# Graph attention taken by halves of the target nodes, with the first half's node tiles normalised, transposed, split and stored inside the second half

## The chip, the cores and the metric

The kernel runs on one core of a Trainium2 chip. The metric is the device time of one execution in microseconds (us), the median of several runs. The engines are named as in the profile: PE is the Tensor engine's multiplications, PEld its weight loads, DVE the Vector engine, ACT the Scalar engine, POOL GpSimd, SP the queue from which nearly all transfers are issued.

## The reference

Four layers on 1250 nodes of 1024 features and 20000 edges; each adds its result to `x`. Only the first two matter here: graph attention with four heads, and a feed-forward layer (`rails`) that starts from the normalised rows.

```python
# attention, on h = layernorm(x)
z = einsum('ni,hif->nhf', h, W)                    # 4 heads of 256 features
e = leaky_relu(el[src] + er[dst], 0.2)
alpha = softmax of e over the edges of each dst
x = x + segment_sum(alpha[:, :, None] * z[src], dst).reshape(N, 1024)
# rails, on xr = layernorm(x) as 64 rails of 16 features
y = einsum('btri,hrij->bthrj', xr, rail_maker)
u = gelu(einsum('bthrj,hrkj->bthrk', y, rail_up_proj))
x = x + u.reshape(b, t, -1) @ w_cproj.T            # 16384 -> 1024
# then a graph convolution and a mixture of experts, both untouched
```

## The kernel before

The nodes lie in ten tiles of 125 rows; `X` (ten tiles of 125 x 1024, f32) stays in SBUF. The stages run one after the other, each in a block of its own with one instruction stream for each engine and semaphores between them: `opening`, `attention`, `rails`, `graph_layer`, `experts`. Engines take their streams strictly in the order written, so the order written is the schedule.

**`attention`.** The edge weights are a dense matrix of counts, so the sum over edges is a matrix product. `body` (line 644) lists 80 steps `(h, half, s)`: head, half of the target nodes (five tiles, 625 columns), tile of source nodes. Ten steps with one head and half make a group `g`. For step `m`:

- ACT writes `low` (line 734) and, after DVE's `argument(m)` (line 660), takes the exponential (line 741).
- DVE's `weigh(m)` (line 668) multiplies by the counts into one of four `wt` buffers (`DEEP = 4`), so it waits until PE has done step `m - 4` (semaphore `used`).
- PE (line 759) multiplies the step's five target tiles `d` into five of the eight PSUM banks, `(5 g + d) % 8`.

In iteration `m` of its loop DVE does `argument(m)`, then `weigh(m - 1)`. Three iterations after a group's last step it does `take(g)` (lines 679, 683, 689): the ten steps' sums of five tiles are divided and added to `X`. The next group's first step reuses two banks of the group before last and then those of the last group: PE waits, for tile `d` of group `g`, until `5 g + d - 7` tiles are taken. That lets tiles 0 to 2 of a group start before the take of the group in front, but not tiles 3 and 4. `pair_stats` (line 697) gives the statistics of 512 finished columns. After the loop come the last take, the last statistics, and `rstd`.

**`rails`, its head.** For each of the ten tiles: DVE normalises (line 1151), PE transposes eight blocks of 128 columns (`turn`, line 1456), ACT rounds to f16 (`x_hi`, line 989), DVE takes the rest (`x_lo`, line 1156), SP stores both parts to DRAM in `xt_d` (lines 880 and 882). PE's first useful work, `hidden("a11", ...)` (line 1471), needs the first half's rows read back from `xt_d` (`x_half(0)`, line 893) and a weight tile (`comb_load`, line 888); its three pieces pass ACT's `gelu` (line 1014) and `a_hi` (line 1024). The projection's first multiplications (line 1486) also need a projection weight: SP loads four 1 MB quarters `b11`, `b12`, `b22`, `b21` at the stage's start (line 875); ACT sums the absolute values of `b12` and `b11` (`w_sum`, line 999), POOL spreads the top, DVE makes a scale (`scale_of`), ACT writes the high part (`w_hi`, line 1039), DVE the low part (`w_lo`, line 1228). ACT's stream mixes `x_hi` of tiles 0 to 8 with three `w_sum`, then `w_hi`. The projection then runs as 7 products for each of 16 units.

Of the kernel before, what the change touches and what calls it, by code (L numbers as in the profile page):

```python
# [15 lines left out]
DIM = 1024  # L16
# [512 lines left out]
def attention(nc, X, ident, ct, cnt, z_d, el, er, deg, dis, stat_parts, spare, mean_var, std, rstd, eps):  # L529
# [6 lines left out]
    BANKS = 8  # L536
    with ExitStack() as ctx:
# [99 lines left out]
        spare = cnt[:].rearrange("p t d -> p (t d)").bitcast(F32)  # L637
        pieces = [spare[:, k * HALF:(k + 1) * HALF] for k in range(6 + DEEP)]
# [4 lines left out]
        ps_o = c.ps("ps_o", [P, BANKS, BANK])  # L643
        body = [(h, half, s) for h in range(HEADS) for half in range(2) for s in range(TILES)]
# [5 lines left out]

        with nc.Block() as block:

            @block.vector
            def _(dve):
                def argument(m):
# [15 lines left out]
                def take(g):  # L671
                    h, half = g // 2, g % 2
# [19 lines left out]
                def pair_stats(g, d):  # L692
# [3 lines left out]
                    t, i = (g % 2) * HALF_T + d, g // 4  # L696
                    nc.vector.bn_stats(stat_parts[:, t, i, :], X[:, t, i * BANK:(i + 1) * BANK]).then_inc(parts_set, 1)

                for m in range(STEPS + 1):
# [7 lines left out]
                    for g in (2, 3, 6):  # L707
# [3 lines left out]
                def layer_of(lo, hi):  # L711
                    for t in range(lo, hi):
                        ag = nc.vector.bn_aggr(mean_var[:, t, :], stat_parts[:, t, :, :])
                    ag.then_inc(layer_set, 1)

                dve.wait_ge(parts_set, 3 * HALF_T)
                layer_of(0, HALF_T)
# [5 lines left out]
                dve.wait_ge(std_set, 1)  # L723
                nc.vector.reciprocal(rstd[:], std[:]).then_inc(rstd_set, 1)
                dve.wait_ge(rstd_set, 1)

            @block.scalar
            def _(act):
                for m in range(STEPS + 1):
# [12 lines left out]
                act.wait_ge(layer_set, 1)  # L742
                nc.scalar.activation(std[:, 0:HALF_T], mean_var[:, 0:HALF_T, 1], ACT.Sqrt, bias=eps[:])
# [4 lines left out]
            def _(pe):  # L748
                pe.wait_ge(ones_set, 1)
                for m, (h, half, s) in enumerate(body):  # L750
                    g = m // TILES
                    if half == 0 and s == 0:
# [8 lines left out]
                    mm.then_inc(used, 1)  # L761


def rails(nc, X, mean_var, rstd, ident, combs, scales, cproj, stat_parts, w_land, row, next_scales, w_next, bias, std, eps, rooms, xt_d):
# [24 lines left out]
    with ExitStack() as ctx:  # L789
# [45 lines left out]
        def turn_bank(t):  # L835

            return 2 * (t % 4) if t < HALF_T else 2 * ((t - HALF_T) % 2)
# [29 lines left out]
        with nc.Block() as block:  # L867

            @block.sync
            def _(sp):  # L870
# [7 lines left out]
                def x_store(t):  # L878
                    sp.wait_ge(xt_hi_set, t + 1)
                    sp.dma_start(xt_d[0, :, t], stage[t % STAGES]["hi"].rearrange("p o f -> p (o f)")).then_inc(stored[t % STAGES], 16)  # L880
                    sp.wait_ge(xt_lo_set, t + 1)
# [74 lines left out]
            def _(pool):  # L956
# [8 lines left out]
                for k in range(STAGES):  # L965
                    pool.wait_ge(stored[k], 32 * TILES // STAGES)
                pool.wait_ge(xt_turned, TILES)
# [16 lines left out]
            def _(act):  # L984
                def x_hi(t):
                    act.wait_ge(xt_turned, t + 1)
                    if t >= STAGES:
                        act.wait_ge(stored[t % STAGES], 32)
# [152 lines left out]
            def _(dve):  # L1141
# [6 lines left out]
                def normalise(t):  # L1148
                    if t >= 2:
                        dve.wait_ge(xt_turned, t - 1)  # L1150
# [3 lines left out]
                def x_lo(t):  # L1154
                    dve.wait_ge(xt_hi_set, t + 1)
# [168 lines left out]
                normalise(0)  # L1324
                normalise(1)
                for t in range(TILES - 1):
# [3 lines left out]
                    if t == 7:  # L1330
                        scale_of(0, 0)
                w_lo(0, 0, 0)
                x_lo(TILES - 1)
                a_lo(0, 0, 0, 0)
                t3(0)
                a_lo(0, 0, 0, 1)
                scale_of(1, 0)
                dve.wait_ge(xn_set, TILES)
# [107 lines left out]
            def _(pe):  # L1446
                pe.sem_inc(acc_sum, 10)

                def turn(t):
                    pe.wait_ge(xn_set, t + 1)  # L1450
                    if t == 4:
# [1043 lines left out]
```

## Time and profile before

| | us |
|---|---|
| median of 3 runs | 2688.07 |
| lowest and highest run | 2685.19, 2688.26 |
| the profiled execution's own time | 2684.76 |
| its span in the trace | 2683.0 |

In the profiled execution PE is busy for 2550.5 us (95% of the span), DVE 1910.7 (71%), ACT 1121.0 (42%), POOL 130.7 (5%). The trace's clock starts with the span. The attention loop lies at 382.9 to 558.6 us, the head of `rails` from 566.7 us on.

### The profile page before, as it was taken

The numbers are of one execution on the slowest core, as the hardware profiler recorded it, in microseconds if no ns is written. First come the engines' busy times: TensorE is split into PE (matmuls) and PEld (weight loads), VectorE is DVE, ScalarE is ACT, GpSimd is POOL, SyncE is SP. The second block draws the span as 40 slices with busy tenths as digits, with TensorE's granted clock in tenths as the row PEclk, the third lists the DMA queues.
The fourth block names the chain that finished last, engine by engine and source line by source line (L and its number), as shares of the span: only waits on it lengthen the run. The fifth ranks groups of instructions, "written<-read, shape, count | busy, mean of one in ns | idle before, by whom it ended". The sixth has DMA issues, their size and how long they took to land. (4 is left out here: it accounts for less than half of the span.)

```text
span 2683.0 us, 33764 instructions
## 1 busy us (share of the span) xinstructions
PE 2550.5 (95%) x12352; PEld 1696.2 (63%) x12352; DVE 1910.7 (71%) x2386; ACT 1121.0 (42%) x1165; POOL 130.7 (5%) x149
## 2 busy tenths in 40 slices
PE   8999549969999999999999999999999999999998
PEld 5555348856666666666666666666666566577776
DVE  6776678879878887987887888798788643454111
ACT  3211256645554555455455455545544212221111
POOL 0000000000000000000000000000000000000222
PEclk9999769979999999999999999999999999999999
DMA  5200400043222223213222222322331002115996
GB/s 163 61 27 30 97 0 1 1 148 75 66 65 70 62 54 92 55 38 93 70 60 56 73 58 55 92 54 49 82 102 48 0 15 62 19 60 189 329 335 194
DMA packets 172696, 214.67 MB, mean 80 GB/s; under 512 B 66522, under 2 KB 116316, under 8 KB 172554
## 3 DMA queue, kind: packets, MB, share of 16 engines
q1 hardware_dynamic: 162694, 194.06, 26.8%
q0 software_dynamic: 4928, 10.25, 1.5%
q10 hardware_dynamic: 4932, 8.30, 0.9%
q8 instruction: 108, 1.77, 0.3%
q14 instruction: 34, 0.28, 0.0%
HBM read 183.48 MB, written 32.52 MB: 81 GB/s over the span
## 5 line engine op out<-in xcount | busy, mean ns | idle before, releaser
L1486 PE MATMUL rails_ps<-keep_own_w1g,rails_hid_hi 128*125 128x512 f16 x2120 | 632.5, 380 | 3.0 <-DVE rails_hid_lo L1220 3.0
L1486 PE MATMUL rails_ps<-keep_own_w,rails_hid_hi 128*125 128x512 f16 x2080 | 618.9, 379 | 3.1 <-issue 2.2
L1486 PE MATMUL rails_ps<-keep_own_w1g,rails_hid_lo 128*125 128x512 f16 x1060 | 402.5, 380 | 0.0
L1486 PE MATMUL rails_ps<-keep_own_w,rails_hid_lo 128*125 128x512 f16 x1040 | 394.2, 379 | 0.0
L1486 PEld LDWEIGHTS rails_ps<-keep_own_w1g,rails_hid_hi 128*125 128x125 f16 x2120 | 285.6, 137 | 157.9 <-issue 4.7
L1486 PEld LDWEIGHTS rails_ps<-keep_own_w,rails_hid_hi 128*125 128x125 f16 x2080 | 279.3, 136 | 155.9 <-DVE keep_X L1274 3.1
L1024 ACT ACTIVATE rails_hid_hi<-rails_raw_a,keep_scale_hidden 128x1000 f16<-128x1000 f32 x210 | 274.7, 1334 | 210.8 <-DVE rails_raw_a L1239 91.8
L1220 DVE SCALAR_TENSOR_TENSOR rails_hid_lo<-rails_raw_a,keep_scale_hidden,rails_hid_hi 128x1000 f16<-128x1000 f32 x210 | 312.0, 1515 | 38.9 <-ACT rails_hid_hi L1024 38.8
L1014 ACT ACTIVATE rails_raw_a<-rails_ps,keep_scale_gelu 128x1000 f32<-128x1000 f32 (+1 forms) x192 | 181.7, 951 | 326.5 <-PE rails_ps L1471 323.2
L1274 DVE SCALAR_TENSOR_TENSOR keep_X<-rails_ps,rails_out_scale,keep_X 125x1024 f32<-125x1024 f32 x180 | 198.6, 1103 | 134.6 <-PE rails_ps L1486 134.6
L1486 PEld LDWEIGHTS rails_ps<-keep_own_w1g,rails_hid_lo 128*125 128x125 f16 x1060 | 145.1, 137 | 84.6 <-issue 0.8
L1486 PEld LDWEIGHTS rails_ps<-keep_own_w,rails_hid_lo 128*125 128x125 f16 x1040 | 142.0, 137 | 82.5
L759 PE MATMUL att_ps_o<-att_zh,counts_room 125*125 125x257 f32 x800 | 175.6, 383 | 6.2 <-DVE counts_room L668 6.2
L999 ACT ACTIVATE rails_raw_a<-carried_w_land 128x2048 f32<-128x2048 f32 x64 | 121.7, 1902 | 138.9 <-DMA carried_w_land<-cproj 138.9
L759 PEld LDWEIGHTS att_ps_o<-att_zh,counts_room 125*125 125x125 f32 x800 | 150.5, 189 | 31.2 <-issue 6.4
L1274 DVE SCALAR_TENSOR_TENSOR rails_acc<-rails_ps,rails_out_scale,rails_acc 125x1024 f32<-125x1024 f32 x135 | 147.9, 1101 | 30.1 <-PE rails_ps L1486 29.8
L305 DVE TENSOR_SCALAR open_hot_src<-open_iota_h,open_src_f 125x1250 f16<-125x1250 f16 x196 | 106.2, 542 | 73.4 <-PE open_ps_count L442 68.9
L417 PE MATMUL open_ps_z<-open_wz,open_xt 128*125 128x512 f32 x320 | 141.4, 595 | 1.1 <-ACT open_xt L474 1.1
L960 POOL PARTITION_ALL_REDUCE rails_tops<-rails_sums x64 | 51.3, 801 | 1672.0 <-ACT rails_raw_a L999 1672.0
L1228 DVE SCALAR_TENSOR_TENSOR keep_own_w1g<-carried_w_land,rails_w_scale,keep_own_w1g 128x2048 f16<-128x2048 f32 x53 | 124.1, 2342 | 0.7 <-ACT keep_own_w1g L1039 0.7
L1228 DVE SCALAR_TENSOR_TENSOR keep_own_w<-carried_w_land,rails_w_scale,keep_own_w 128x2048 f16<-128x2048 f32 x52 | 121.8, 2342 | 0.0
L442 PE MATMUL open_ps_count<-open_hot_src,open_hot_dst 125*125 125x512 f16 (+1 forms) x588 | 114.7, 350 | 0.0
(381 smaller groups left out, 3494.1 us busy)
## 6 DMA issues: line engine op xcount, KB each, us to landing
carried_w_land<-cproj SPq DMA_DIRECT2D x79, 1024.0 KB
ffn_w<-W SPq DMA_DIRECT2D x51, 1024.0 KB, 12.7
rails_xs<-xt_d SPq DMA_DIRECT2D x124, 78.1 KB, 5.3
xt_d<-rails_acc SPq DMA_DIRECT2D x20, 250.0 KB
keep_X<-x SPq DMA_DIRECT2D x10, 448.0 KB
z_d<-open_z SPq DMA_DIRECT2D x10, 448.0 KB
att_zh<-z_d SPq DMA_DIRECT2D x4, 1120.0 KB
xn_d<-ffn_xn SPq DMA_DIRECT2D x10, 448.0 KB
```

The costliest lines, as they stand in the source:

```text
L305: nc.vector.tensor_scalar(hot_src[k][:], iota_h[:], src_f[:, bass.ds((first + g) * GROUP + k, 1)], None, ALU.is_equal)
L417: mm = nc.tensor.matmul(ps_z[:, half, :], xt[t % 2][:, k, :], wz[:, k, half * BANK:(half + 1) * BANK], start=(k == 0), stop=(k == KT - 1))
L442: mm = nc.tensor.matmul(ps_count[:, a:b], hot_dst[k][:], hot_src[k][:, a:b], start=False, stop=False)
L759: mm = nc.tensor.matmul(ps_o[:, bank(g, d), 0:ZW], wt[m % DEEP][:, d * P:(d + 1) * P], zh[:, h, s, :], start=(s == 0), stop=(s == TILES - 1))
L960: nc.gpsimd.partition_all_reduce(tops[:, TOP[name]:TOP[name] + 1], sums[:, TOP[name]:TOP[name] + 1], 128, bass.bass_isa.ReduceOp.max).then ...
L999: nc.scalar.activation(junk, b_of[name], ACT.Abs, accum_out=sums[:, k:k + 1]).then_inc(summed, 1)
L1014: nc.scalar.activation(to, source, ACT.Gelu, scale=scales["gelu"][:, 0:1]).then_inc(gelu_set[name], 1)
L1024: nc.scalar.activation(hid[(q + b) % 2]["hi"][:, :, PIECES[piece]], raw[SOURCE_A[q]][:, :, PIECES[piece]], ACT.Copy, scale=scales["hidden" ...
L1220: nc.vector.scalar_tensor_tensor(part["lo"][:, :, PIECES[piece]], raw[SOURCE_A[q]][:, :, PIECES[piece]], scales["hidden"][:, 0:1], part["h ...
L1228: nc.vector.scalar_tensor_tensor(part["lo"], b_of[SOURCE_W[q]], w_scale[:, k:k + 1].bitcast(F32), part["hi"], ALU.mult, ALU.subtract).then ...
L1274: nc.vector.scalar_tensor_tensor(to, ps[0:P, a:b, :], out_scale[0:P, k:k + 1], to, ALU.mult, ALU.add).then_inc(acc_used, 1)
L1486: mm = nc.tensor.matmul(ps[0:P, t, :], hid[(q + b) % 2][l][:, k, t * P:(t + 1) * P], w[(q + b) % 2][r][:, k, :], start=(k == 0 and i == 0) ...
```

## The change

`attention` takes the half as its outer loop and the head inside it, so group `g` is head `g % 4` of half `g // 4`, and the first five tiles of `X` are final after group 3. Their statistics, `rstd` and a scaled copy `rstd_up` are made in iterations 49 to 51 (a square root between the exponentials of ACT). In the second half each of the five tiles is normalised by DVE (iterations 52, 54, 60, 62, 70), transposed by PE after steps 54, 56, 64, 66 and 74 into the two banks that the next group will use, rounded and split by ACT and DVE three iterations later (now in two pieces of 128 x 500), and stored by SP. `rails` then turns only tiles 5 to 9. SP issues `x_half(0)` and `comb_load` first and the four weight quarters after them; ACT's and DVE's head is reordered.

```diff
+    TURN_STEP = {54: 0, 56: 1, 64: 2, 66: 3, 74: 4}
-        body = [(h, half, s) for h in range(HEADS) for half in range(2) for s in range(TILES)]
+        body = [(h, half, s) for half in range(2) for h in range(HEADS) for s in range(TILES)]
+        def turned(t, a):
+            g = list(TURN_STEP)[t] // TILES
+            return ps_all[:, bank(g, HALF_T + a), 0:4 * P].rearrange("p (b f) -> p b f", f=P)
+            @block.sync
+                for t in range(HALF_T):
+                    for i, (n, done) in enumerate((("hi", xt_hi_set), ("lo", xt_lo_set))):
+                        sp.wait_ge(done, 2 * t + 2)
+                        sp.dma_start(xt_d[i, :, t], stage[t % 2][n]...).then_inc(stored[t % 2], 16)
...
+                def normalise(t):
+                    if t >= 2:
+                        dve.wait_ge(xt_turned, t - 1)
+                    nc.vector.tensor_scalar(xn[t % 2], X[:, t, :], mean_var[:, t, 0:1], rstd_up[:, t:t + 1], ...)
+                def x_lo(t):
+                    for a in range(2):
+                        dve.wait_ge(xt_hi_set, 2 * t + a + 1)
+                        nc.vector.tensor_tensor(stage[t % 2]["lo"][:, 4 * a:4 * a + 4, :], turned(t, a), ...)
...
-                    for g in (2, 3, 6):
+                    for g in (1, 3, 5):
...
+                    if m == 49:
+                        dve.wait_ge(parts_set, 2 * HALF_T)
+                        layer_of(0, HALF_T)
+                    if m == 51:
+                        first_rstd()
+                    if m in (52, 54, 60, 62, 70):
+                        normalise((52, 54, 60, 62, 70).index(m))
+                    if m - 3 in TURN_STEP:
+                        x_lo(TURN_STEP[m - 3])
...
             def _(act):
+                def x_hi(t):
+                    act.wait_ge(xt_turned, t + 1)
+                    if t >= 2:
+                        act.wait_ge(stored[t % 2], 32 * (t // 2))
+                    for a in range(2):
+                        nc.scalar.copy(stage[t % 2]["hi"][:, 4 * a:4 * a + 4, :], turned(t, a)).then_inc(xt_hi_set, 1)
...
+                    if m == 50:
+                        act.wait_ge(layer_set, 1)
+                        nc.scalar.activation(std[:, 0:HALF_T], mean_var[:, 0:HALF_T, 1], ACT.Sqrt, bias=eps[:]).then_inc(std_set, 1)
+                    if m - 3 in TURN_STEP:
+                        x_hi(TURN_STEP[m - 3])
...
             def _(pe):
+                def turn(t, g):
+                    pe.wait_ge(xn_set, t + 1)
+                    pe.wait_ge(taken, g * HALF_T)
+                    if t >= 1:
+                        pe.wait_ge(xt_lo_set, 2 * t)
+                    for k in range(KT):
+                        mm = nc.tensor.transpose(turned(t, k // 4)[:, k % 4, :], xn[t % 2][:, k * 128:(k + 1) * 128], ...)
+                    mm.then_inc(xt_turned, 1)
...
                 for m, (h, half, s) in enumerate(body):
+                    if m in (60, 70):
+                        pe.wait_ge(xt_lo_set, (8 if m == 70 else 4))
...
                     mm.then_inc(used, 1)
+                    if m in TURN_STEP:
+                        turn(TURN_STEP[m], g)
--- rails, SP
+                x_half(0, first_in)
+                comb_load(0, 0, 0, first_in)
                 for name in ("b11", "b12", "b22", "b21"):
                     w_load(name, 0)
-                comb_load(0, 0, 0, first_in)
                 comb_load(1, 0, 1)
-                for t in range(HALF_T):
+                for t in range(HALF_T, TILES):
                     x_store(t)
                 for k in range(STAGES):
                     sp.wait_ge(stored[k], 32)
-                x_half(0, first_in)
-                for t in range(HALF_T, TILES):
-                    x_store(t)
-                for k in range(STAGES):
-                    sp.wait_ge(stored[k], 32 * TILES // STAGES)
                 x_half(1, xs_in[0])
--- rails, ACT
-                for t in range(TILES - 1):
-                    x_hi(t)
-                    if t == 3:
-                        w_sum("b12", 0, "a12", None)
-                    if t == 5:
-                        w_sum("b11", 0, "a12", None)
-                    if t == 7:
-                        w_sum("b22", 0, "a12", None)
+                x_hi(5)
+                x_hi(6)
+                gelu("a11", 0, 0, None, None)
+                x_hi(7)
+                w_sum("b12", 0, "a12", None)
+                w_sum("b11", 0, "a12", None)
+                gelu("a11", 1, 0, None, None)
+                x_hi(8)
+                gelu("a11", 2, 0, None, None)
+                x_hi(9)
+                a_hi(0, 0, 0, 0)
                 w_hi(0, 0, 0)
-                gelu("a11", 0, 0, None, None)
-                gelu("a11", 1, 0, None, None)
-                x_hi(TILES - 1)
-                a_hi(0, 0, 0, 0)
-                gelu("a11", 2, 0, None, None)
                 a_hi(0, 0, 0, 1)
+                w_sum("b22", 0, "a12", None)
                 w_hi(0, 1, 0)
--- rails, PE
-                for t in range(TILES - 1):
-                    turn(t)
+                turn(5)
+                turn(6)
                 pe.wait_ge(first_in, 128)
                 hidden("a11", 0, None, 0)
                 hidden("a11", 1, None, 0)
-                turn(TILES - 1)
+                turn(7)
+                turn(8)
                 hidden("a11", 2, None, 0)
+                turn(9)
```

DVE's head of `rails` now normalises tiles 5 and 6, then for tiles 5 to 9 does `x_lo` and the normalisation two tiles on, with `scale_of(0, 0)` after tile 8; then `a_lo` of the first piece, `w_lo`, `a_lo` of the second piece and `t3`.

## Rows read from the trace of the kernel before

**Rows 1.** Windows by stage: busy time of each engine (instructions), clock share, DMA share, GB/s.

```profile
core 0: us, PE busy (x) PEld busy (x) DVE busy (x) ACT busy (x) POOL busy (x), PEclk, DMA share, GB/s
382.90:558.60 175.70, 175.63 (x800) 150.42 (x800) 146.68 (x235) 112.65 (x158) 0.00 (x0) 0.99 0.00 1
566.70:600.00 33.30, 20.83 (x92) 17.05 (x93) 23.54 (x30) 22.75 (x24) 1.08 (x3) 0.50 0.85 291
600.00:605.00 5.00, 4.99 (x13) 2.72 (x14) 4.93 (x7) 1.68 (x2) 4.18 (x1) 0.52 0.36 69
614.60:616.50 1.90, 0.06 (x2) 0.03 (x2) 1.79 (x2) 1.90 (x3) 0.00 (x0) 1.00 0.05 14
616.50:2683.00 2066.50, 2033.68 (x10056) 1341.16 (x10056) 1455.11 (x1357) 875.06 (x809) 103.76 (x117) 0.99 0.32 86
```

**Rows 2.** Timeline of the attention loop around a take: start, duration, engine, line.

```profile
512.96 0.81 DVE L668 SCALAR_TENSOR_TENSOR counts_room<-counts_room 125x625 f32<-125x625 f32 x1 [0.58 <-PE att_ps_o L759]
...
515.13 0.16 DVE L679 TENSOR_SCALAR att_total<-att_ps_o 125x5 f32<-125x5 f32 x1 [1.36 <-PE att_ps_o L759]
...
515.55 2.05 DVE L689 SCALAR_TENSOR_TENSOR keep_X<-att_ps_o,att_inv,keep_X 125x256 f32<-125x256 f32 x5
517.51 0.86 DVE L660 SCALAR_TENSOR_TENSOR counts_room<-att_row_a,keep_el,counts_room 125x625 f32<-125x625 f32 x1
...
519.01 0.86 DVE L660 SCALAR_TENSOR_TENSOR counts_room<-att_row_a,keep_el,counts_room 125x625 f32<-125x625 f32 x1
```

**Rows 3.** Timeline of PE in the last stage: one tile's turn among multiplications.

```profile
2397.78 1.02 PE L2305 MATMUL ffn_ps_t<-keep_ident,ffn_xn 125*128 125x125 f32 x8
2398.64 0.28 PE L2318 MATMUL ffn_ps_a<-keep_own_w1g,ffn_xt 128*125 128x264 f16 x1
```

**Rows 4.** Groups of instructions by line and shape (busy us, mean ns, idle before).

```profile
L1730 DVE TENSOR_TENSOR graph_xt_lo<-graph_ps_x,graph_xt_hi 128x500 f16<-128x500 f32 x20 | 12.6, 670 | 6.1 <-ACT graph_xt_hi L1672 6.0
L1672 ACT CAST graph_xt_hi<-graph_ps_x 128x500 f16<-128x500 f32 x20 | 10.4, 569 | 21.7 <-PE graph_ps_x L1896 21.7
L989 ACT CAST rails_acc<-rails_ps 128x1000 f16<-128x1000 f32 x10 | 9.9, 991 | 10.4 <-PE rails_ps L1456 10.4
L1151 DVE TENSOR_SCALAR rails_acc<-keep_X,keep_mean_var,rails_rstd_up 125x1024 f32<-125x1024 f32 x10 | 8.0, 804 | 0.1
```

**Rows 5.** Timeline of ACT at the end of the attention loop.

```profile
551.42 1.28 ACT L743 ACT_TABLE_LOAD   x1
```

**Rows 6.** Timeline of the head of rails (SPq rows are issues).

```profile
566.71 2.82 SPq L875 DMA_DIRECT2D carried_w_land<-cproj  x4
...
573.93 1.22 SPq L888 DMA_DIRECT2D rails_cm<-keep_comb_hi  x2
...
577.71 1.92 ACT L999 ACTIVATE rails_raw_a<-carried_w_land 128x2048 f32<-128x2048 f32 x1
...
589.26 1.76 SPq L893 DMA_DIRECT2D rails_xs<-xt_d  x4
...
592.70 1.43 PE L1471 MATMUL rails_ps<-rails_xs,rails_cm 128*128 128x250 f16 x8 [0.72 <-DMA rails_xs<-xt_d]
592.91 2.00 ACT L1039 ACTIVATE keep_own_w1g<-carried_w_land,rails_w_scale 128x2048 f16<-128x2048 f32 x1
...
594.82 1.65 ACT L1014 ACTIVATE rails_raw_a<-rails_ps,keep_scale_gelu 128x1000 f32<-128x1000 f32 x2
594.95 2.35 DVE L1228 SCALAR_TENSOR_TENSOR keep_own_w1g<-carried_w_land,rails_w_scale,keep_own_w1g 128x2048 f16<-128x2048 f32 x1 [0.70 <-ACT keep_own_w1g L1039]
...
597.22 1.16 ACT L1024 ACTIVATE rails_hid_hi<-rails_raw_a,keep_scale_hidden 128x1000 f16<-128x1000 f32 x1
...
600.01 1.08 PE L1486 MATMUL rails_ps<-keep_own_w1g,rails_hid_hi 128*125 128x512 f16 x2 [3.03 <-DVE rails_hid_lo L1220]
```

**Rows 7.** Timeline of PE after the first product.

```profile
616.48 0.60 PE L1471 MATMUL rails_ps<-rails_xs,rails_cm 128*128 128x250 f16 x4 [1.84 <-ACT rails_raw_a L1014]
```

**Rows 8.** Windows: DMA rate while the weight quarters stream.

```profile
572.00:574.00 2.00, 0.97 (x5) 0.97 (x6) 2.00 (x4) 0.69 (x1) 0.00 (x0) 0.50 1.04 398
```

More of the change, by code:

```diff
@@ L526, in _, with attention @@
                                              ACT.Copy, scale=up_scale[:, 0:1].bitcast(F32)).then_inc(hi_set, 1)
-def attention(nc, X, ident, ct, cnt, z_d, el, er, deg, dis, stat_parts, spare, mean_var, std, rstd, eps):
+def attention(nc, X, ident, ct, cnt, z_d, el, er, deg, dis, stat_parts, spare, mean_var, std, rstd, eps, xt_d):
     HALF_T = TILES // 2
@@ L634, in _ @@
                         spread(HEADS + 2 * h + 1, col_b, h)
-        spare = cnt[:].rearrange("p t d -> p (t d)").bitcast(F32)
-        pieces = [spare[:, k * HALF:(k + 1) * HALF] for k in range(6 + DEEP)]
+        xn = [spare[1][0:P, k * DIM:(k + 1) * DIM] for k in range(2)]
+        stage = [{n: spare[0][:, (2 * k + i) * 500:(2 * k + i + 1) * 500].bitcast(F16).rearrange("p (o f) -> p o f", o=KT)
+                  for i, n in enumerate(("hi", "lo"))} for k in range(2)]
+        rstd_up = c.sb("rstd_up", [P, HALF_T], F32)
+        rstd_up_set, xn_set, xt_turned = c.sem("rstd_up_set"), c.sem("xn_set"), c.sem("xt_turned")
+        xt_hi_set, xt_lo_set, stored = c.sem("xt_hi_set"), c.sem("xt_lo_set"), [c.sem(f"xt_stored{k}") for k in range(2)]
+        pool_of = cnt[:].rearrange("p t d -> p (t d)").bitcast(F32)
+        pieces = [pool_of[:, k * HALF:(k + 1) * HALF] for k in range(6 + DEEP)]
         low, arg, wexp, wt = pieces[0:2], pieces[2:4], pieces[4:6], pieces[6:6 + DEEP]
@@ L671, in take @@
                 def take(g):
-                    h, half = g // 2, g % 2
+                    h, half = g % HEADS, g // HEADS
                     dve.wait_ge(used, (g + 1) * TILES)
@@ L695, in pair_stats, with layer_of @@
                         dve.wait_ge(taken, HALF_T * (g + 1))
-                    t, i = (g % 2) * HALF_T + d, g // 4
+                    t, i = (g // HEADS) * HALF_T + d, g % HEADS // 2
                     nc.vector.bn_stats(stat_parts[:, t, i, :], X[:, t, i * BANK:(i + 1) * BANK]).then_inc(parts_set, 1)
+                def layer_of(lo, hi):
+                    for t in range(lo, hi):
+                        ag = nc.vector.bn_aggr(mean_var[:, t, :], stat_parts[:, t, :, :])
+                    ag.then_inc(layer_set, 1)
                 for m in range(STEPS + 1):
@@ L835, in turn_bank @@
         def turn_bank(t):
-            return 2 * (t % 4) if t < HALF_T else 2 * ((t - HALF_T) % 2)
+            return 2 * ((t - HALF_T) % 2)
         def turned(t):
@@ L1323, in _ @@
                 nc.vector.memset(next_peaks[:], 0.0).then_inc(next_blank, 1)
-                normalise(0)
-                normalise(1)
-                for t in range(TILES - 1):
+                normalise(5)
+                normalise(6)
+                for t in range(HALF_T, TILES):
                     x_lo(t)
@@ L1329, in _ @@
                         normalise(t + 2)
-                    if t == 7:
+                    if t == 8:
                         scale_of(0, 0)
+                a_lo(0, 0, 0, 0)
                 w_lo(0, 0, 0)
-                x_lo(TILES - 1)
-                a_lo(0, 0, 0, 0)
+                a_lo(0, 0, 0, 1)
                 t3(0)
-                a_lo(0, 0, 0, 1)
                 scale_of(1, 0)
-                dve.wait_ge(xn_set, TILES)
+                dve.wait_ge(xn_set, HALF_T)
                 nc.vector.tensor_tensor(quarter_of(0, 1), quarter_of(0, 1), quarter_of(1, 1), ALU.subtract)
@@ L1503, in hidden_first @@
                         hidden("a22", 2, ("a21", 0), 0)
-                for t in range(TILES - 1):
-                    turn(t)
+                turn(5)
+                turn(6)
                 pe.wait_ge(first_in, 128)
@@ L2447, in program @@
             opening(nc, ident, room, counts, ct, cnt, deg, indeg, X_all, x, W0, a_l, a_r, z_d, el, er, src, dst, maker, up, combs, scales, spare, eps)
-            attention(nc, X, ident, ct, cnt, z_d, el, er, deg, dis, stat_parts, spare, mean_var, std, rstd, eps)
+            attention(nc, X, ident, ct, cnt, z_d, el, er, deg, dis, stat_parts, spare, mean_var, std, rstd, eps, xt_d)
         recycle(nc)
```

60 lines of the change are left out of this document (32 added, 28 removed).

## The prediction

> **What bounds the kernel now.** I first cut the span into stages with the windows view. In the attention loop PE is busy for 175.63 of 175.70 us at clock share 0.99, and from 616.5 us to the end for 2033.68 of 2066.50 [rows 1]. So both stretches last as long as PE's work, and whatever happens before 616.5 us moves the rest as a block. Between them, in the head of `rails`, PE works 20.83 of 33.3 us at half clock and no engine is full: a chain sets the end there. The timeline around a take gives the loop's beat: DVE's last weighing before it waits for PE's step 58 (512.96) and the take for step 59 (515.13), so a step is 2.17 us; two `argument` starts behind the take are 1.50 us apart (517.51, 519.01), which is DVE's own pace when it has lost time [rows 2]. DVE therefore regains 0.67 us a step. The head's timeline shows what the first projection (600.01) came after: `b12` summed (577.71), the high part (592.91), the low part (594.95 to 597.30), then the tail of tile 9 on DVE [rows 6].
>
> **The loop: turns.** Half outside or head outside costs PE the same 80 steps; all heads' `z` are loaded in both. Added to PE are five turns of eight transposes. Among other work at full clock one takes 2398.64 - 2397.78 = 0.86 us [rows 3], five 4.3 us. Nothing hides them, since PE never idles there.
>
> **The loop: waits.** ACT's `x_hi` and DVE's `x_lo` now wait for the turn; behind them in order stand ACT's next exponential and DVE's next weighings and the next take. ACT needs 2 x 0.57 us, DVE 0.67 for the second piece [rows 4], with hand-overs about 2.0 us after a turn's end. DVE reaches `x_lo(0)` (iteration 57, after weighing step 56) long before PE ends step 54 and stands still. After the turn of step 54 PE still has steps 55 and 56 ready, 4.3 us, while DVE weighs step 57 by about 3.5 us: no wait. The second turn follows at once, after step 56; call its end T. PE then does steps 57 to 59 (6.5 us) and tiles 0 to 2 of step 60 (1.3 us), until T + 7.8; tile 3 wants the first tile of `take(5)`. DVE before that take: `x_lo(1)` until T + 2.0, four iterations of 1.50 for steps 59 to 62, two normalisations of 0.80 [rows 4], so the take begins at T + 9.6, and its first tile stands 0.83 us later (515.13 to 515.55 + 2.05 / 5) [rows 2]: T + 10.4. PE waits 2.6 us. Before, the take began as step 59 ended, its first tile stood 0.8 us on and PE wanted it 1.3 us on: no wait. At step 70 there is one normalisation instead of two: 1.8 us. After the turn of step 74 there is no further take in the loop. The loop grows by 4.3 + 2.6 + 1.8 = 8.7 us. Bounds: 4.3 if DVE is never late; 12 if each iteration behind a turn takes 1.9 us instead of 1.50 (eight iterations, 0.4 more each).
>
> **The square root among the exponentials.** A table load takes 1.28 us on ACT [rows 5]; two of them and the 0.3 us root delay the exponential of step 50 by 2.9 us, `rstd` and the first normalisation add 1.35 on DVE. Cover up to `take(4)`: two iterations regain 1.33, DVE's 1.36 us idle before a take [rows 2], and 0.47 us by which a take may slip (1.3 - 0.83). If ACT had no lead, PE would wait 1.1 us at step 50; ACT is busy 112.65 of 175.70 us [rows 1], so it has a lead, and I take 0. If the cover were gone it would be 4.3 us. The Trainium skill, "ScalarE: Activation LUTs", section "What ACT_TABLE_LOAD costs", counts a drain beside each load, 2.66 us for a switch, and its next section advises all exponentials first, then all roots, which speaks against this edit. The trace agrees with 1.28 us for the load alone; by the page's figure the sum would be some 1 us higher with a lead of 2.7 us (an estimate from that page). The five stores from the loop cost nothing: DMA share is 0.00 there [rows 1], and SP has nothing else to do.
>
> **The head.** Five turns leave it, but its end is a chain through ACT. SP issues `x_half(0)` (1.76 us) and four `comb_load` (0.61 each) before the weights, so these start at 566.71 + 4.20 = 570.9 instead of 566.7. The four read-backs were usable 3.4 us after the first issue (589.26 to 592.70), 1.7 after the last [rows 6]. So `hidden` starts near 572.6, ends near 574.0 (1.43), the turn of tile 7 at half clock near 575.8, its `x_hi` near 577.0. The quarters flow at 398 GB/s [rows 8], 2.6 us for each MB: `b12`, second in line, is there at 570.9 + 1.7 + 5.3 = 577.9, later than that `x_hi`, and sets the start. From there ACT's new order: two `w_sum` 3.84, `gelu` 0.83, `x_hi(8)` 0.99, a narrower `gelu` up to 0.83, `x_hi(9)` 0.99, `a_hi` 1.16, and from `w_hi`'s start to `w_lo`'s end 4.39 (592.91 to 597.30): 13.0 us [rows 4, 6]. First multiplication at 590.9 instead of 600.0: 9.1 us saved. Bounds: 10.0 if `b12` is early and `x_hi(7)` sets the start; 7.2 if the transfers go at the head's mean of 291 GB/s [rows 1].
>
> At nothing I take three things. `w_sum(b22)` (1.92) now stands on ACT behind the second `a_hi`, and POOL's fill of `acc` behind it: both are covered by the first product tile, which keeps PE busy some 5 us at clock 0.52 [rows 1]; without that cover 1.9 us. The second half's read-back waits for the last store: `x_lo(9)` ends near 586.6, store and read-back take 3.4 each as above, 593.4, and PE wants it at 596. The chain from the first multiplication to 616.48, where PE last waits for ACT [rows 7], keeps its instructions and order, so the saving passes through it whole.
>
> **Sum.** +8.7 - 9.1 = -0.4 us. The profiled execution took 2684.76 us (span 2683.0), 3.3 below the median of 2688.07; on the median's scale that is 2687.7. A difference under 0.2% (5.4 us) is about what a measurement of this kernel cannot tell from none.
>
> **The rivals.**
> - *Faster, DVE is not late.* If the normalisations and `x_lo` slip into DVE's idle time, the two waits of 4.4 us vanish, and with `b12` early (0.9 more) the sum is -5.7: 2682.4. For it: DVE is busy only 146.68 of 175.70 us. Against: that idle time lies while it stands at `x_lo`, not before the takes. 0.19.
> - *Slower, the weights come late.* Every us by which `b12` lands after 577.9 is a us on the first projection, since ACT stands at its `w_sum` with `x_hi(8)` and all that follows queued behind. It decides from 583.7 on (2693.5). For it: SP's 4.2 us of issues ahead, small packets of 250 bytes. Against: even at 291 GB/s it lands at 579.8. 0.10.
> - *PE's clock falls in the new waits.* After the head's pauses the first 5 us of products ran at 0.52 [rows 1], some 2.4 us lost; twice, 4.8 more gives 2692.5. Against: the 1.9 us wait at 614.6 left the clock at 1.00. 0.08.
> - *The square root is not covered*: +1.1, 2688.8. The Trainium skill's rule on batching roots, above, is this case. 0.05.
> - *The two sides cancel*, 2685 to 2691: 0.58.
>
> **Chances and range.** The last three are within 0.2%, but late weights, a clock fall or an uncovered root can add up, for which I move 0.05 to slower: faster 0.19, same 0.66, slower 0.15. The range holds the cancelling case, the faster rival nearly to its end and the clock's fall: 2682 to 2693.
>
> **What would show it.** In the loop PE should idle twice, 2 to 3 us each, in steps 60 and 70, released by a take (line of `keep_X`), and five groups of eight transposes of 0.9 us; the loop some 184 us long. ACT should show two table loads near step 50 with PE unbroken. In the head the first projection should stand some 24 us after the first issue instead of 33.3, with `w_sum(b12)` waiting for its transfer, and the same 16.5 us to PE's last wait. No idle time at steps 60 and 70, or a `b12` several us later, would make the prediction wrong.

## The result and the profile after

| | before | after |
|---|---|---|
| median of 8 runs, us | 2685.59 | 2694.03 |
| lowest and highest | 2684.57, 2688.26 | 2691.98, 2694.59 |
| profiled execution, us (span) | 2684.76 (2683.0) | 2691.98 (2690.3) |

The changed kernel takes 1.0028 times as long, 95% interval [1.0017, 1.0039]: slower by 0.28%, and outside the predicted range of 2682 to 2693 us. Between the two profiled executions the difference is 7.2 us, and I account for that; the 1.2 us by which the medians differ more (8.4) stand in no trace.

The windows view of after, by stage, answers to [rows 1].

```profile
core 0: us, PE busy (x) PEld busy (x) DVE busy (x) ACT busy (x) POOL busy (x), PEclk, DMA share, GB/s
382.90:573.30 190.40, 183.97 (x840) 156.82 (x840) 156.31 (x252) 119.58 (x170) 0.00 (x0) 0.97 0.04 14
581.40:607.70 26.30, 9.65 (x53) 8.53 (x53) 13.89 (x20) 18.31 (x18) 0.74 (x2) 0.63 0.80 273
523.00:526.00 3.00, 3.00 (x8) 2.33 (x9) 3.00 (x7) 0.85 (x2) 0.00 (x0) 0.50 0.00 0
551.00:554.00 3.00, 3.00 (x9) 2.34 (x9) 3.00 (x6) 1.60 (x3) 0.00 (x0) 0.55 0.00 0
623.80:2690.00 2066.20, 2034.33 (x10056) 1341.34 (x10056) 1455.68 (x1357) 876.67 (x809) 103.87 (x117) 0.99 0.32 86
```

The stretch from PE's last wait on is as long as before (2066.20 against 2066.50), so all of the difference arises ahead of it. The loop takes 190.4 us instead of 175.7, and PE is no longer full in it: 183.97 busy. In the two windows of 3 us the granted clock (PEclk) is 0.50 and 0.55, that is at or near 1.2 GHz, half of the full 2.4, while PE is busy throughout.

PE's timeline in the second half's loop of after shows where.

```profile
496.74 9.80 PE L829 MATMUL att_ps_o<-att_zh,counts_room 125*125 125x257 f32 x44 [1.98 <-DVE keep_X L730]
506.38 1.02 PE L814 MATMUL att_ps_o<-keep_ident,keep_own_w 125*128 125x125 f32 x8
507.23 4.50 PE L829 MATMUL att_ps_o<-att_zh,counts_room 125*125 125x257 f32 x20
...
522.83 11.49 PE L829 MATMUL att_ps_o<-att_zh,counts_room 125*125 125x257 f32 x44 [2.44 <-DVE keep_X L730]
...
550.00 11.49 PE L829 MATMUL att_ps_o<-att_zh,counts_room 125*125 125x257 f32 x44 [1.83 <-DVE keep_X L730]
```

One turn takes 507.23 - 506.38 = 0.85 us. PE waits for a take three times, at steps 50, 60 and 70: 1.98 + 2.44 + 1.83 = 6.25 us. And the same 44 multiplications last 9.80 us behind the first wait but 11.49 behind the second and the third: that is the clock, 1.69 us each time.

The head of `rails` in after, from its timeline (SPq rows are issues), answers to [rows 6] and [rows 7].

```profile
581.42 1.76 SPq L965 DMA_DIRECT2D rails_xs<-xt_d  x4
...
585.78 2.60 SPq L947 DMA_DIRECT2D carried_w_land<-cproj  x4
...
587.04 1.43 PE L1533 MATMUL rails_ps<-rails_xs,rails_cm 128*128 128x250 f16 x8 [0.68 <-DMA rails_cm<-early_comb_lo]
...
594.86 1.91 ACT L1065 ACTIVATE rails_raw_a<-carried_w_land 128x2048 f32<-128x2048 f32 x1 [3.69 <-DMA carried_w_land<-cproj]
...
607.70 1.08 PE L1548 MATMUL rails_ps<-keep_own_w1g,rails_hid_hi 128*125 128x512 f16 x2 [13.45 <-DVE keep_own_w1g L1293]
...
623.81 0.60 PE L1533 MATMUL rails_ps<-rails_xs,rails_cm 128*128 128x250 f16 x4 [1.85 <-ACT rails_raw_a L1080]
```

I count the head from its first issue, H (566.71 before, 581.42 after: 14.7 later). The first projection stands at H + 26.3 instead of H + 33.3, a saving of 7.0; PE's last wait ends at H + 42.4 instead of H + 49.8, 7.4. The sum: +14.7 - 7.4 = +7.3 us, the span's difference. Of the 14.7, five turns are 4.25, the three waits 6.25, the clock 3.4; some 0.8 remain. About 0.5 of that is how idle time is counted: the loop starts a multiplication every 0.217 us (20 of them in the 4.34 us from 507.23 on), yet each is shown some 0.38 us long, so from start to start each wait is 0.16 us longer than the idle time shown. The other 0.3 I can't assign.

### The profile page after: what moved, and what is told of

Its sections match the earlier page's. It is cut to its first block and busy times, and to the rows that moved or that the text cites. A ratio compares the mean times of both kernels' runs of the same rounds, so it can differ in the third digit from the quotient of the medians.

```text
span 2690.3 us, 33779 instructions
## 1 busy us (share of the span) xinstructions
PE 2548.0 (95%) x12352; PEld 1694.2 (63%) x12352; DVE 1911.2 (71%) x2393; ACT 1125.0 (42%) x1172; POOL 131.2 (5%) x149
## 5 line engine op out<-in xcount | busy, mean ns | idle before, releaser
L1548 PE MATMUL rails_ps<-keep_own_w1g,rails_hid_hi 128*125 128x512 f16 x2120 | 632.1, 380 | 13.4 <-DVE keep_own_w1g L1293 13.4
L1285 DVE SCALAR_TENSOR_TENSOR rails_hid_lo<-rails_raw_a,keep_scale_hidden,rails_hid_hi 128x1000 f16<-128x1000 f32 x210 | 312.3, 1517 | 39.6 <-ACT rails_hid_hi L1090 39.4
```

The source lines that it names most:

```text
L1285: nc.vector.scalar_tensor_tensor(part["lo"][:, :, PIECES[piece]], raw[SOURCE_A[q]][:, :, PIECES[piece]], scales["hidden"][:, 0:1], part["h ...
L1548: mm = nc.tensor.matmul(ps[0:P, t, :], hid[(q + b) % 2][l][:, k, t * P:(t + 1) * P], w[(q + b) % 2][r][:, k, :], start=(k == 0 and i == 0) ...
```

## Experiments

In the figures below a ratio is to the kernel before on the same chip. "Waits" are PE's for `keep_X` in the loop. On three of the chips used below the kernel before has medians of 2685.98, 2686.32 and 2686.79 us, so a difference between the medians of two experiments is good to about 1 us; what a wait or a turn costs is read from the traces.

**The order alone.** The old kernel with the half as outer loop, and nothing else of the change.

```diff
-        body = [(h, half, s) for h in range(HEADS) for half in range(2) for s in range(TILES)]
+        body = [(h, half, s) for half in range(2) for h in range(HEADS) for s in range(TILES)]
...
-                    for g in (2, 3, 6):
+                    for g in (1, 3, 5):
```

> Only the order of the 80 steps is changed (half of the target nodes outside, head inside), with the statistics that follow it; all ten tiles are turned in the head of rails as before. Theory (the loss comes from turns, PE's three waits for a take and two falls of PE's clock, none of which this kernel has): the loop lasts 175.7 us as before, PE waits for takes 0.2 us at a time, and the time is that of before, 2685.6 within 1.5 us. Rival (the order itself costs): the loop is some us longer and the time 2688 to 2692.

2686.12 us, ratio 1.0002 [0.9993, 1.0011]; the head starts at 567.01. The order costs nothing that this run shows; the loss is in what was put into the second half.

**The split two iterations later.** After, with ACT's `x_hi` and DVE's `x_lo` five iterations behind the turn instead of three.

```diff
-                    if m - 3 in TURN_STEP:
+                    if m - 5 in TURN_STEP:
```

> The changed kernel with ACT's and DVE's splitting of a turned tile five loop iterations after the turn's step instead of three, so that both reach it when the turn is just done and do not stand still. Theory (DVE is late at the takes because it stood still at the split, and the clock falls because of PE's waits): the waits at steps 60 and 70 (2.44 and 1.83 us) vanish, the clock stays at 1.00 from step 51 to the end of the loop, the loop shrinks from 190.3 to some 182 us and the time falls by 8 us to 2686. Rival A (the clock falls because of the transposes): waits gone, clock still falls near steps 60 and 70, time 2690. Rival B (DVE is late for its own work, not for standing still): the waits stay within 1 us of what they are, time 2693 to 2694.

2686.35 us, ratio 1.0001 [0.9992, 1.0010], 7.7 below after. PE's timeline of this kernel:

```profile
496.34 9.80 PE L829 MATMUL att_ps_o<-att_zh,counts_room 125*125 125x257 f32 x44 [1.97 <-DVE keep_X L730]
505.98 1.02 PE L814 MATMUL att_ps_o<-keep_ident,keep_own_w 125*128 125x125 f32 x8
...
512.02 17.51 PE L829 MATMUL att_ps_o<-att_zh,counts_room 125*125 125x257 f32 x80
...
535.42 17.61 PE L829 MATMUL att_ps_o<-att_zh,counts_room 125*125 125x257 f32 x80
```

All five turns are there, the waits at steps 60 and 70 are gone, and with them both falls of the clock. So DVE standing still for the turn made these waits, and the transposes themselves don't lower the clock. The wait at step 50 remains.

**No square root in the loop.**

```diff
-nc.scalar.activation(std[:, 0:HALF_T], mean_var[:, 0:HALF_T, 1], ACT.Sqrt, bias=eps[:]).then_inc(std_set, 1)
+nc.scalar.activation(std[:, 0:HALF_T], mean_var[:, 0:HALF_T, 1], ACT.Identity, bias=eps[:]).then_inc(std_set, 1)
```

> The changed kernel with the first half's square root replaced by an identity on ACT, so no table is loaded inside the loop (the first half's tiles are then scaled by one over the variance: part of the computation is left out). Theory (two table loads make DVE late at the take before step 50): the 1.98 us wait at step 50 vanishes, all else stays, time 2692. Rival (the statistics and the reciprocals on DVE make it late): the wait stays above 1 us and the time at 2693 to 2694.

2688.97 us, ratio 1.0012 [1.0003, 1.0021], 5 below after where 2 were expected. The wait at step 50 is gone, so the root made it. Another 1.69 us came from the clock, in PE's timeline of this kernel:

```profile
523.11 9.80 PE L829 MATMUL att_ps_o<-att_zh,counts_room 125*125 125x257 f32 x44 [2.44 <-DVE keep_X L730]
...
548.60 11.49 PE L829 MATMUL att_ps_o<-att_zh,counts_room 125*125 125x257 f32 x44 [1.83 <-DVE keep_X L730]
```

The wait at step 60 is as long as in after, yet the clock didn't fall behind it; behind the shorter one at step 70 it did. From the loop's first multiplication to the head's first issue this trace is 3.6 us shorter than that of after (194.9 instead of 198.5), which is the one wait and the one fall; the rest of the 5 us is not seen in it.

**Waits without turns.** The order-only kernel, with five idle DVE operations (0.8 us each) ahead of two takes; nothing is transposed in the loop.

```diff
+                        if g in (5, 6):
+                            for k in range(5):
...
+                                nc.vector.tensor_scalar(idle_out, X[:, 0, :], X[:, 0, 0:1], X[:, 0, 1:2], ...)
                         take(g)
```

> The kernel of the first experiment (order only, no turn in the loop) with five idle DVE operations of 0.8 us ahead of the takes of groups 5 and 6, so that PE waits in steps 60 and 70 although it transposes nothing. Theory (PE's clock falls because of its waits): two waits of 2.0 to 2.6 us, after at least one of them PE's clock falls to 0.50 for some 3 us and the loop loses 2 us more; time 2690.5 to 2694.5. Rival (the fall needs the transposes): the same waits, clock 1.00 throughout, time 2690.5 at most.

2693.29 us, ratio 1.0024 [1.0015, 1.0033]: waits of 2.37 and 2.48 us cost 7.2 us against the order-only kernel (7.0 by the traces, from the loop's first multiplication to the head's first issue). Its windows behind the first wait and around the second:

```profile
521.00:525.00 4.00, 3.99 (x11) 3.18 (x12) 4.00 (x8) 1.43 (x2) 0.00 (x0) 0.59 0.00 0
547.00:551.00 4.00, 3.87 (x18) 3.33 (x19) 4.00 (x9) 1.48 (x3) 0.00 (x0) 1.00 0.00 0
```

The clock falls behind waits alone, with no transpose near; here behind the one at step 60 and not behind the longer one at step 70.

**The changed kernel again, and the one without a root again.**

> The changed kernel once more, unaltered. Theory: PE's three waits come at the same places with the same lengths (1.98, 2.44, 1.83 within 0.1), the granted clock falls behind the ones at steps 60 and 70 again, and the pieces of 44 matmuls behind them last 11.49 us. Rival: the fall is a matter of chance in each execution: one of the two pieces or both last 9.80 us, at the same waits.

2692.73 us; waits 1.97, 2.44, 1.83, the pieces behind them 9.80, 11.49, 11.49.

> e3_no_root once more, unaltered (the root is left out). Theory: what the engine did before a wait decides whether the granted clock falls behind it, so the same waits give the same falls: the piece behind step 60 (wait 2.44) lasts 9.80 us and the piece behind step 70 (wait 1.83) 11.49, as before. Rival: each fall is a matter of chance: the piece behind step 60 lasts 11.49 us this time, or that behind step 70 9.80.

2689.82 us; again 9.80 behind the 2.44 at step 60 and 11.49 behind the 1.83 at step 70. Each kernel repeated its own pattern, two executions of the one and three of the other (the next experiment has the same loop), so chance that differs from execution to execution is an unlikely cause.

**`b12` first.** After, with the first two weight quarters exchanged.

```diff
-                for name in ("b11", "b12", "b22", "b21"):
+                for name in ("b12", "b11", "b22", "b21"):
```

> The changed kernel with the first two projection weight quarters loaded in the other order, b12 before b11. Theory (ACT stands 3.7 us for b12, which lands late, and everything in the head follows its sum): the sum of b12 starts some 2.5 us earlier, the first projection follows 2 us earlier in the head (24.2 us after the first issue instead of 26.3), time 2692. Rival (another link sets the first projection, such as ACT's own sequence or b11 landing last): less than 0.7 us.

2692.14 us, ratio 1.0025 [1.0014, 1.0035]. The ratio alone can't tell this from after (1.0028), so the gain is read from the trace. The head starts at 582.40; ACT's and PE's timeline:

```profile
593.06 1.91 ACT L1065 ACTIVATE rails_raw_a<-carried_w_land 128x2048 f32<-128x2048 f32 x1 [0.91 <-DMA carried_w_land<-cproj]
...
606.49 1.08 PE L1548 MATMUL rails_ps<-keep_own_w1g,rails_hid_hi 128*125 128x512 f16 x2 [11.26 <-DVE keep_own_w1g L1293]
...
612.11 0.82 PE L1533 MATMUL rails_ps<-rails_xs,rails_cm 128*128 128x250 f16 x8 [1.37 <-DMA rails_xs<-xt_d]
```

The first projection stands at H + 24.1, 2.2 us earlier than in after: `b12`'s landing set the head, as the prediction's chain has it. But PE now waits 1.37 us for the read-back of the second half, and its last wait ends at H + 41.2 (623.63), only 1.2 us earlier.

**Later split, `b12` first, and ACT's head reordered** (`x_hi(8)` ahead of the sums, the second and third `gelu` behind `w_hi`).

```diff
                 x_hi(7)
+                x_hi(8)
                 w_sum("b12", 0, "a12", None)
                 w_sum("b11", 0, "a12", None)
-                gelu("a11", 1, 0, None, None)
-                x_hi(8)
-                gelu("a11", 2, 0, None, None)
                 x_hi(9)
                 a_hi(0, 0, 0, 0)
                 w_hi(0, 0, 0)
+                gelu("a11", 1, 0, None, None)
+                gelu("a11", 2, 0, None, None)
```

> The changed kernel with the split five iterations after the turn, b12 loaded before b11, and ACT's head in another order: x_hi(8) ahead of the two sums, the second and third gelu behind w_hi. Theory (in the head everything from the sum of b11 to the low part of the weight is one chain on ACT, and taking 2.5 us of other work out of it moves the first projection by as much): first projection some 22 us after the head's first issue instead of 24.1 with b12 first alone, time 2686.35 - 2 - 2 = 2682.4, faster than before by 0.1%. Rival (the split of the last tiles or the transfers bind there): the second 2 us don't come, 2684.4.

2687.30 us, ratio 1.0006 [0.9997, 1.0015]: a miss, though its first step held. The timeline, with the head's start at 573.29:

```profile
594.78 1.09 PE L1548 MATMUL rails_ps<-keep_own_w1g,rails_hid_hi 128*125 128x512 f16 x2 [9.99 <-DVE keep_own_w1g L1293]
...
599.66 1.76 SPq L965 DMA_DIRECT2D rails_xs<-xt_d  x4
...
602.96 1.43 PE L1533 MATMUL rails_ps<-rails_xs,rails_cm 128*128 128x250 f16 x8 [3.83 <-DMA rails_xs<-xt_d]
...
617.04 0.60 PE L1533 MATMUL rails_ps<-rails_xs,rails_cm 128*128 128x250 f16 x4 [1.84 <-ACT rails_raw_a L1080]
```

The first projection came at H + 21.5, but the read-back of the second half is issued only at H + 26.4, and PE's last wait ends at H + 43.8, no earlier than with the later split alone (615.99 with H at 572.94: H + 43.1). The gain went into that wait.

**The same with the root on POOL.** The root of the first half as a bit guess and four Newton steps in 18 small operations.

```diff
-                        nc.scalar.activation(std[:, 0:HALF_T], mean_var[:, 0:HALF_T, 1], ACT.Sqrt, bias=eps[:]).then_inc(std_set, 1)
...
+                            ins = nc.gpsimd.tensor_tensor(product[0][:], y, y, ALU.mult)
+                            ins = nc.gpsimd.tensor_tensor(product[1][:], product[0][:], var[:], ALU.mult)
+                            ins = nc.gpsimd.tensor_scalar(product[2][:], product[1][:], -0.5, 1.5, ALU.mult, ALU.add)
+                            ins = nc.gpsimd.tensor_tensor(to, y, product[2][:], ALU.mult)
```

> The kernel of the run before this one, with the first half's reciprocal square root taken from ACT to POOL (a guess from the exponent bits and four Newton steps on 125 x 5 values), so that no table is loaded in the loop; the first two normalisations move to iterations 54 and 55. Theory: the wait of 2.0 us at step 50 vanishes and nothing takes its place, the loop lasts 180 us, time 2680.4, 0.2% faster than before. Rival (DVE's work in group 5 fills the slack, so the wait comes back at step 60): time 2682 to 2684.

2685.33 us, ratio 0.9994 [0.9985, 1.0003]. The waits left the loop, and the time is 2.0 us below the combined kernel's on the same chip, as much as the wait at step 50 had cost. The 2680.4 expected was reckoned from what the combined kernel was expected to take, so its miss is the same as there. In the head POOL now came late (timeline of POOL and ACT):

```profile
586.46 0.19 ACT L1089 ACTIVATION_READ_ACCUMULATOR rails_raw_a<-carried_w_land 128x1 f32 x1
...
592.43 0.72 POOL L1052 PARTITION_ALL_REDUCE rails_tops<-rails_sums  x2 [96.57 <-issue]
```

The spread of the tops starts 8 us after the first sum's end (584.37) and 5.8 after the second's, and the scale, `w_hi` and the first projection (H + 27.0) wait for it. With the root on ACT, in the combined kernel, it started 0.2 us after its sum (586.05, the sum's end at 585.82). Of the 5.5 us by which the first projection is later than there, only 0.6 reach PE's last wait (H + 44.4 against H + 43.8), since PE no longer waits for the read-back.

**Stores ahead of the last two quarters.** The combined kernel (later split, `b12` first, new order) once more, with `b22` issued behind the stores of four of the second half's five tiles, the second `comb_load` behind all of them and `b21` behind the read-back.

```diff
-                for name in ("b12", "b11", "b22", "b21"):
+                for name in ("b12", "b11"):
                     w_load(name, 0)
-                comb_load(1, 0, 1)
-                for t in range(HALF_T, TILES):
+                for t in range(HALF_T, TILES - 1):
                     x_store(t)
+                w_load("b22", 0)
+                x_store(TILES - 1)
+                comb_load(1, 0, 1)
                 for k in range(STAGES):
                     sp.wait_ge(stored[k], 32)
                 x_half(1, xs_in[0])
                 x_load(1, 0, 1)
+                w_load("b21", 0)
```

> e5_later_and_head with one thing more: b22 is issued behind the stores of four of the second half's five tiles, and b21 behind the read-back of the second half, so that 4 MB of weights no longer stand ahead of the second half's stores on the DMA queues. Theory: that order is what made the read-back late (PE waited 3.83 us for it at 602.96); the wait shrinks to under 1 us, PE's last wait of the head ends about 43.75 - 3.3 = 40.5 us after the first issue of the head, and the time is 2687.3 - 3.3 = 2684. Rival: the stores are late for their own sake (the turns and splits); the wait stays over 3 us and the time at 2687.

2682.66 us, ratio 0.9985 [0.9976, 0.9994], 4.6 below the combined kernel. Timeline, the head's start at 574.75:

```profile
602.19 0.83 PE L1536 MATMUL rails_ps<-rails_xs,rails_cm 128*128 128x250 f16 x8 [1.41 <-DMA rails_xs<-xt_d]
...
614.17 0.60 PE L1536 MATMUL rails_ps<-rails_xs,rails_cm 128*128 128x250 f16 x4 [1.84 <-ACT rails_raw_a L1083]
```

The wait shrinks from 3.83 to 1.41 (under 1 was expected) and PE's last one ends at H + 39.4 instead of H + 43.8. That is 4.3 for 2.4 us of wait, and the clock is the rest: behind the long wait it stood at 0.50 (603 to 607 us) and `hidden`'s eight multiplications took 1.43 us, behind the short one at 1.00 (602.2 to 606) and they took 0.83. The order of issues was what kept the read-back late.

**The root under the take.** The later split, with the root moved to iteration 53, where ACT idles while DVE takes group 4.

```diff
-                    if m == 50:
+                    if m == 53:
                         act.wait_ge(layer_set, 1)
...
-                    if m == 51:
+                    if m == 54:
                         first_rstd()
-                    if m in (52, 54, 60, 62, 70):
+                    if m in (54, 55, 60, 62, 70):
```

> e2_split_later with the first half's root moved from iteration 50 to 53, where ScalarE stands idle for 2.55 us while VectorE takes group 4; the first two tiles are normalised in iterations 54 and 55 in place of 52 and 54. Theory: the two table loads then lie in that idle time, PE's wait at step 50 falls from 1.97 to under 0.5 us, and the time from 2686.35 to about 2684.7. Rival: the loads delay the exponentials behind the take instead and the wait moves to step 60 or into a later one: 2686.3.

2683.73 us, ratio 0.9989 [0.9980, 0.9998], 2.6 below the later split alone (2.3 by the traces, from the loop's first multiplication to the head's first issue: 188.2 instead of 190.5). Timeline of ACT, DVE and PE (PE's line begins where the window cuts the stretch):

```profile
493.37 1.28 ACT L800 ACT_TABLE_LOAD   x1
...
495.68 1.28 ACT L797 ACT_TABLE_LOAD   x1
...
495.65 0.23 DVE L720 TENSOR_SCALAR att_total<-att_ps_o 125x4 f32<-125x4 f32 x2 [0.84 <-PE att_ps_o L829]
...
479.63 26.90 PE L829 MATMUL att_ps_o<-att_zh,counts_room 125*125 125x257 f32 x123
```

Both loads are there, and PE runs through step 50 without a break. Nothing moved to step 60.

**Both.** The stores ahead, and the root under the take.

> e8_stores_ahead and the root of e9_root_under_take together. If both gains hold and add: 2684 - 1.6 = 2682.4, ratio 0.9985 to the kernel before. If only one of them holds: 2684 to 2686.

2680.53 us, ratio 0.9976 [0.9967, 0.9985]: 6.3 us below the kernel before, and faster than the change as it was made (1.0028). Timeline of its head, which starts at 571.93:

```profile
593.49 1.09 PE L1551 MATMUL rails_ps<-keep_own_w1g,rails_hid_hi 128*125 128x512 f16 x2 [8.73 <-DVE keep_own_w1g L1296]
...
611.30 0.60 PE L1536 MATMUL rails_ps<-rails_xs,rails_cm 128*128 128x250 f16 x4 [1.84 <-ACT rails_raw_a L1083]
```

The head starts 5.2 us later than before, 0.7 of them because this loop began later, and is 10.4 us shorter to PE's last wait (H + 39.4 instead of H + 49.8). The two profiled spans differ by 3.4 us (2679.6 against 2683.0) and not by that 5.2, because PE waits 1.88 us once in the last stage of this execution, which the edit doesn't touch.

## Why the prediction failed

The prediction added up to -0.4 us, and the traces differ by +7.3. Of these 7.7 us, 3.4 are the clock, 2.0 the wait behind the root, 1.7 the head and 0.8 the remainder, less 0.2 by which turns and waits came out shorter. The clock, the root and the late weights were each named as rivals; I priced them one at a time and gave 0.05 to their adding up, and all three came together. The starting point hid part of this: 2687.7 was built on a median of three runs, 2688.07, where eight runs gave 2685.59, so against the measured 2694.03 the error looks like 6.3 us, where between the medians, +8.4 against -0.4, it is 8.8.

**Right.** The turns: 0.85 us each, 0.86 said. The waits at steps 60 and 70: 2.44 and 1.83, said 2.6 and 1.8, and made as described, by DVE standing still at `x_lo` and being late to take. DVE's timeline in after, answering to [rows 2]:

```profile
508.04 1.26 DVE L686 TENSOR_TENSOR keep_own_w1g<-att_ps_o,keep_own_w1g 128x500 f16<-128x500 f32 x2 [3.06 <-ACT keep_own_w1g L783]
...
521.88 0.16 DVE L720 TENSOR_SCALAR att_total<-att_ps_o 125x5 f32<-125x5 f32 x1
...
522.29 2.05 DVE L730 SCALAR_TENSOR_TENSOR keep_X<-att_ps_o,att_inv,keep_X 125x256 f32<-125x256 f32 x5
```

DVE stands for 3.06 us before the first split, and the take in front of step 60 starts without idle time, unlike the one in [rows 2]: DVE is the late one. The chain behind `b12` was right too: 607.70 - 594.86 = 12.8 us, said 13.0; and from the first projection to PE's last wait it is 16.1, said 16.5.

**Step 1 that failed: "Against: the 1.9 us wait at 614.6 left the clock at 1.00. 0.08."** I let one wait that did no harm [rows 1, 7] speak for waits elsewhere. In after the clock fell behind two waits of three, 3.4 us. That waits cause it without transposes is shown (waits without turns). What decides, among waits of about this length, is not: 2.44 us let it fall in after, and not in the kernel without the root, 2.48 not, 1.83 always did, where it came at step 70. Nor does the place in the span: the wait at step 60 ended at 523.11 without a fall, and at 522.83 and, in the two other executions of this loop, at 523.53 and 523.82 with one. Each kernel repeats its pattern; what in it decides stays open.

**Step 2: the square root, "I take 0", or 1.1 if ACT had no lead.** It cost 1.98. ACT and DVE near step 50 in after:

```profile
486.35 1.28 ACT L800 ACT_TABLE_LOAD   x1
...
488.67 1.28 ACT L797 ACT_TABLE_LOAD   x1
...
488.69 0.87 DVE L701 SCALAR_TENSOR_TENSOR counts_room<-att_row_a,keep_el,counts_room 125x625 f32<-125x625 f32 x1 [0.53 <-ACT counts_room L790]
490.80 0.81 DVE L709 SCALAR_TENSOR_TENSOR counts_room<-counts_room 125x625 f32<-125x625 f32 x1 [1.24 <-ACT counts_room L797]
...
495.68 0.22 DVE L720 TENSOR_SCALAR att_total<-att_ps_o 125x4 f32<-125x4 f32 x2
```

The chain was as described: ACT's loads kept DVE waiting, and then came `rstd` and a normalisation. That delay is 0.53 + 1.24 us of idle time and 1.14 of work, 2.9 us where I had reckoned with 4.3. But the cover was overestimated by more: I had 3.2 us (1.33 + 1.36 + 0.47), besides a lead of ACT that was inferred from its busy share; just before its load each of ACT's exponentials waits 0.66 us for DVE, so it has none. The statistics that DVE does just ahead (five of 0.69 us, the aggregations 0.51) were not counted into its pace. With the root under the take DVE stands idle before this take for 0.84 us and not 1.36, and in the iterations ahead it already goes at its own pace (`argument` at 490.22, 491.72 and 493.22), so nothing is left there to regain the 1.33 with. That leaves a cover of 0.84 + 0.47 = 1.3 us, and 2.9 - 1.3 = 1.6 of the 1.98 is explained. Without the root the wait is gone; with the root placed in ACT's idle time it is gone as well. The Trainium skill's advice ("ScalarE: Activation LUTs", "Table sets: the hidden batching unit"), exponentials first and roots after, pointed the right way. Its drain of some 1.38 us beside each load ("What ACT_TABLE_LOAD costs") is not seen: the root starts at 487.64, as its load ends.

**Step 3: "there at 570.9 + 1.7 + 5.3 = 577.9".** The term was mis-sized. `w_sum(b12)` starts at H + 13.4, said H + 11.2, so the head saved 7.0 and not 9.1. 398 GB/s [rows 8] is the rate of the full stream. The windows of after, from the weights' first microseconds on (last column GB/s):

```profile
587.00:589.00 2.00, 1.96 (x12) 1.74 (x13) 2.00 (x3) 1.30 (x2) 0.00 (x0) 0.50 0.86 198
589.00:591.00 2.00, 2.00 (x12) 2.00 (x11) 0.51 (x1) 1.01 (x2) 0.00 (x0) 0.50 0.89 324
591.00:593.00 2.00, 1.02 (x8) 0.71 (x7) 1.79 (x2) 0.17 (x1) 0.00 (x0) 0.94 1.03 382
```

The stream reaches the rate I reckoned with only after four microseconds. With `b12` first its sum starts at H + 10.7 instead of H + 13.4: those 2.8 us for 1 MB are near the 2.6 of the sum, so what was missing lies at the stream's start. That order gave the first projection 2.2 us back.

**A step that would have failed next: the second half's read-back "at nothing".** I said usable at 593.4, H + 26.7. In after it is issued at 607.76, H + 26.3, and was hidden only because the projection was late itself. The stores had been counted as if the queues were empty; 4 MB of weights stood ahead of them. The last store was issued at H + 22.1 in after, H + 17.6 in the combined kernel and H + 23.5 with the root on POOL (603.56, 590.87, 594.98), and yet the read-back is issued at H + 26.3 to 26.4 in all three: the splits don't set it. With the stores ahead of two quarters it moved to H + 24.0 (598.75).

The sum as it should have read: turns 4.25, waits 6.25, clock 3.4, remainder 0.8, head -7.4: +7.3.

## What to carry to other kernels

Where an engine is full, put fill-in work for the others only where their idle time is before the next hand-over, not after it: here two iterations more between a turn and its split, and three for the root, took away 7.7 and 2.6 us with the same instructions. A wait of some 2 us on a full PE may cost nearly its length again in clock (1.69 us here), so price it with and without. When transfers are moved forward, follow what they now stand ahead of to its own consumer.

## What was not expected of the hardware

- The granted clock fell to 1.2 GHz behind PE waits of 1.83 to 2.44 us (1.69 us lost each time) and stayed at 2.4 GHz behind others of 1.84 to 2.48; the same kernel repeated the same falls.
- After 18 small operations on POOL, its next all-reduce came 5.8 us after its last input, where 0.2 us was seen with the root on ACT. The Trainium skill ("GPSIMD Engine Reference", "2.1 Instruction dispatch") counts some 6 us for the first call of freshly loaded code; the size agrees, but no record here shows a load, so that this is the cause was not shown.
- Transposes between multiplications left the clock at full speed: with the later split, all five turns lie in unbroken stretches and cost 0.85 us each.
